# Diagonal Gram tiles in two passes and a transpose instead of three passes, with the row-vector column turned two value pieces later

## The diff under test

For a diagonal tile, low x high is the transpose of high x low. The diagonal groups now run high x high alone into the ring bank, and high x low into a second bank (`cross_bank`, the four banks outside the ring). ScalarE copies both out, GpSimd adds the cross tile to the equal one, TensorE transposes the copied cross tile (float32, four transposes for a group), and VectorE adds the transposed tile (`add_turned`) before it takes the diagonal. A group now holds tiles whose places in `tri` lie evenly apart (`diag_tiles`, for example 0, 1, 7, 6). `COLT_AT` goes from piece 3 to 5 (in the last batch from 2 to 3).

```diff
-    COLT_AT = {False: 3, True: 2}
+    COLT_AT = {False: 5, True: 3}
+        cross_bank = bank[:PM - 1:-1]
+        def diag_tiles(k):
+            m, i0 = k * HB // T, k * HB % T
+            return [i0 + (i if i0 < T // 2 else HB - 1 - i) for i in range(HB)]
+        def diag_at(k):
+            m, tiles = k * HB // T, diag_tiles(k)
+            first, step = tile_at(tiles[0], tiles[0]), tile_at(tiles[1], tiles[1]) - tile_at(tiles[0], tiles[0])
+            return tri[:, m, :].rearrange("p (t f) -> p t f", t=TILES)[:, first:first + (HB - 1) * step + 1:step, :]
+        def cross_at(k):
+            return mask_l[:, 1 + k // HALF, k % HALF * BANK:(k % HALF + 1) * BANK]
 # GpSimd
-                pool.wait_ge(sq_ready, nth(1, b, 0))
+                for k in range(DG):
+                    pool.wait_ge(cross_copied, nth(DG, b, k))
+                    pool.wait_ge(diag_copied, nth(DG, b, k))
+                    nc.gpsimd.tensor_tensor(diag_at(k), diag_at(k), four(cross_at(k)), ALU.add).then_inc(diag_added, 1)
+                pool.wait_ge(sq_ready, nth(2, b, 0))
                 nc.gpsimd.tensor_tensor(nrm[:, :], sq[:, L, :], half_pos[:, :], ALU.pow).then_inc(nrm_ready, 1)
 # ScalarE
                 for k in range(DG):
                     act.wait_ge(full["diag"], nth(DG, b, k))
-                    for i in range(HB):
-                        ins = nc.scalar.activation(tri_at(m, i0 + i, i0 + i, 1), where["diag", k][0][:, i * P:(i + 1) * P], ACT.Copy)
-                    ins.then_inc(diag_copied, 1)
+                    nc.scalar.activation(diag_at(k), four(where["diag", k][0][:, :]), ACT.Copy).then_inc(diag_copied, 1)
+                    act.wait_ge(cross_full, nth(DG, b, k))
+                    nc.scalar.activation(cross_at(k), cross_bank[k][:, :], ACT.Copy).then_inc(cross_copied, 1)
 # VectorE
+                def add_turned(k):
+                    dve.wait_ge(diag_added, nth(DG, b, k))
+                    dve.wait_ge(turned, nth(DG, b, k))
+                    nc.vector.tensor_tensor(diag_at(k), four(cross_bank[k][:, :]), diag_at(k), ALU.add).then_inc(diag_whole, 1)
+                add_turned(0)
+                for k in range(1, DG - 1):
+                    add_turned(k)
+                    squares(k - 1)
                 if not last:
                     statistics(0, b)
                     statistics(1, b)
                 low("v", b, 0, where["v", 0][0])
+                add_turned(DG - 1)
+                squares(DG - 2)
                 dve.wait_ge(nrm_ready, nth(1, b, 0))
 ...
+                low("v", b, 1, where["v", 1][0])
+                squares(DG - 1)
+                dve.wait_ge(sq_ready, nth(2, b, 1))
                 nc.vector.tensor_scalar_mul(col[:, G, :], sq[:, G, :], 0.5).then_inc(col_ready, 1)
-                low("v", b, 1, where["v", 1][0])
 # TensorE
+                def turn(k):
+                    pe.wait_ge(cross_copied, nth(DG, b, k))
+                    for i in range(HB):
+                        last = transpose(cross_bank[k][:, i * P:(i + 1) * P], cross_at(k)[:, i * P:(i + 1) * P])
+                    last.then_inc(turned, 1)
-                        for i in range(HB):
-                            last = gram(m, i0 + i, i0 + i, 1, bank_[:, i * P:(i + 1) * P])
+                        for i, t in enumerate(tiles):
+                            last = gram(m, t, t, 1, bank_[:, i * P:(i + 1) * P], EQUAL)
                         last.then_inc(full["diag"], 1)
+                        if b > 0:
+                            pe.wait_ge(out_ready, nth(T, b - 1, T // 2 + k))
+                        else:
+                            pe.wait_ge(wall_ready, 3)
+                        for i, t in enumerate(tiles):
+                            last = gram(m, t, t, 1, cross_bank[k][:, i * P:(i + 1) * P], CROSS)
+                        last.then_inc(cross_full, 1)
+                        if k > 0:
+                            turn(k - 1)
+                    if (kind, k) == ("v", 1):
+                        turn(DG - 1)
```

More of the change, by code:

```diff
@@ L47 @@
 PASSES = ((HI, HI), (HI, LO), (LO, HI))
+EQUAL, CROSS = ((HI, HI),), ((HI, LO),)
 def gnn_kernel(nc, x, adj, w_lang, w_grav, w_v, w_o, gate_logit, log_sigma, out):
@@ L236, in gnn_kernel @@
         lo_ready = {k: sem(f"{k}_lo") for k in ("v", "h", "z")}
+        cross_full, cross_copied, turned = sem("cross_full"), sem("cross_copied"), sem("turned")
+        diag_added, diag_whole = sem("diag_added"), sem("diag_whole")
         diag_copied, off_done = sem("diag_copied"), sem("off_done")
@@ L341, in tri_at, with four @@
             return tri[:, m, at:at + n * P]
+        def diag_tiles(k):
[7 more added lines that the diff above has]
+            return mask_l[:, 1 + k // HALF, k % HALF * BANK:(k % HALF + 1) * BANK]
+        def four(ap):
+            return ap.rearrange("p (i f) -> p i f", i=HB)
         def masked(m, i):
@@ L648, in batch @@
                     act.wait_ge(full["diag"], nth(DG, b, k))
-                    m, i0 = k * HB // T, k * HB % T
-                    for i in range(HB):
-                        ins = nc.scalar.activation(tri_at(m, i0 + i, i0 + i, 1), where["diag", k][0][:, i * P:(i + 1) * P], ACT.Copy)
-                    ins.then_inc(diag_copied, 1)
+                    nc.scalar.activation(diag_at(k), four(where["diag", k][0][:, :]), ACT.Copy).then_inc(diag_copied, 1)
+                    act.wait_ge(cross_full, nth(DG, b, k))
+                    nc.scalar.activation(cross_at(k), cross_bank[k][:, :], ACT.Copy).then_inc(cross_copied, 1)
                 if not last:
@@ L884, in batch, with squares @@
                 steps[1] = 0
[L886 to L889, removed]
+                def add_turned(k):
+                    dve.wait_ge(diag_added, nth(DG, b, k))
+                    dve.wait_ge(turned, nth(DG, b, k))
+                    nc.vector.tensor_tensor(diag_at(k), four(cross_bank[k][:, :]), diag_at(k), ALU.add).then_inc(diag_whole, 1)
+                def squares(k):
+                    m = k * HB // T
+                    dve.wait_ge(diag_whole, nth(DG, b, k))
+                    for i in diag_tiles(k):
                         ins = nc.vector.scalar_tensor_tensor(masked(m, 0)[:, i * P:(i + 1) * P], tri_at(m, i, i, 1), 1.0, ident[:, :], ALU.mult, ALU.mult,
                                                              accum_out=sq[:, m, i:i + 1])
-                    if m == L:
+                    if k % 2 == 1:
                         ins.then_inc(sq_ready, 1)
+                add_turned(0)
+                for k in range(1, DG - 1):
+                    add_turned(k)
+                    squares(k - 1)
                 if not last:
@@ L998, in free_of, with product @@
                 pe.wait_ge(FREED[kind], nth(COUNT[kind], batch_of(kind, b) + back, k))
-            def product(dst, pairs):
-                n = len(pairs) * len(PASSES)
+            def product(dst, pairs, passes=PASSES):
+                n = len(pairs) * len(passes)
                 at = 0
                 for lhs, rhs in pairs:
-                    for pl, pr in PASSES:
+                    for pl, pr in passes:
                         last = nc.tensor.matmul(dst, lhs(pl), rhs(pr), start=at == 0, stop=at == n - 1)
@@ L1025, in v_piece, with gram @@
                 last.then_inc(full["v"], 1)
-            def gram(m, i, j, n, dst):
+            def gram(m, i, j, n, dst, passes=PASSES):
                 return product(dst, [(lambda p, c=c: zT[m][:, p, c, i * P:(i + 1) * P],
-                                      lambda p, c=c: zT[m][:, p, c, j * P:(j + n) * P]) for c in range(KC)])
+                                      lambda p, c=c: zT[m][:, p, c, j * P:(j + n) * P]) for c in range(KC)], passes)
             def transpose_weights(w, k, where):
@@ L1107, in batch @@
                             pe.wait_ge(lo_ready["z"], nth(ZT, b, (m + 1) * ZT // 2 - 1))
-                        for i in range(HB):
-                            last = gram(m, i0 + i, i0 + i, 1, bank_[:, i * P:(i + 1) * P])
+                        tiles = diag_tiles(k)
+                        for i, t in enumerate(tiles):
+                            last = gram(m, t, t, 1, bank_[:, i * P:(i + 1) * P], EQUAL)
                         last.then_inc(full["diag"], 1)
+                        if b > 0:
[9 more added lines that the diff above has]
+                        turn(DG - 1)
                     if kind == "v":
```

## The program it belongs to

```python
h   = relu(layernorm(x))
z_l, z_g, v = h @ W_lang.T, h @ W_grav.T, h @ W_V.T
zn  = z_l / max(norm(z_l), EPS)
A_l = max(zn @ zn.T, 0) * (1 - eye)
sq  = sum(z_g * z_g, -1)
A_g = exp(-max(sq + sq.T - 2 * z_g @ z_g.T, 0) / (2 sigma^2)) * (1 - eye)
K   = w_l * rownorm(A_l * adj) + (1 - w_l) * rownorm(A_g * adj)
out = x + (K @ v) @ W_O.T
```

## The kernel as it stood

| | us |
|---|---|
| time, median of 3 runs (1257.66 to 1261.35) | 1258.08 |
| the profiled execution's own time | 1260.33 |
| span in the profile | 1258.3 |
| PE busy | 1242.2 (99%) |
| DVE busy | 826.2 (66%) |
| ACT busy | 528.5 (42%) |
| POOL busy | 278.3 (22%) |
| PE's share of the chain that ended last | 87% |

### Profiler output for the unedited kernel

The page is one execution under the profiler, slowest core; times in us unless marked ns, Lnnn a source line. Parts: engine busy times, 40 slices in busy tenths (PEclk is TensorE's granted clock), DMA queues, the critical chain, the costliest instruction groups (busy, mean ns, idle before and its releaser), DMA issues.

```text
span 1258.3 us, 19597 instructions
## 1 busy us (share of the span) xinstructions
PE 1242.2 (99%) x7475; PEld 656.7 (52%) x7475; DVE 826.2 (66%) x2009; ACT 528.5 (42%) x769; POOL 278.3 (22%) x585
## 2 busy tenths in 40 slices
PE   7999999999999999999999999999999999999998
PEld 4464544655446554555446454464544655446653
DVE  4456877377764777457764678747777377763785
ACT  4334355244543445344462434524355244441331
POOL 3013222131402323032230313113221132400000
PEclk9999999999999999999999999999999999999999
DMA  6015478464883559653695437845477364872157
GB/s 251 1 34 134 91 170 184 111 149 96 202 180 106 125 109 204 163 143 81 140 206 161 119 79 159 196 136 139 88 170 188 108 146 96 194 174 74 51 113 190
DMA packets 336926, 171.76 MB, mean 136 GB/s; under 512 B 300864, under 2 KB 300992, under 8 KB 335808
## 3 DMA queue, kind: packets, MB, share of 16 engines
q1 hardware_dynamic: 336832, 170.51, 57.3%
HBM read 79.69 MB, written 16.84 MB: 77 GB/s over the span
## 4 chain that ended last, share of the span: by engine, by line
PE 87%; DVE 5%; DMA 3%; ACT 2%; issue 2%; SPq 0%; POOL 0%; POOLq 0%; ACTq 0%; DVEq 0%
PE bank L1006 64%; PE bank L1141 21%; PE bank L1052 1%; DMA planeT<-plane 1%; ACT mask_g L715 1%; PE bank L993 1%; DMA KT<-in_x_dram 1%; DVE mask_g L861 1%; ACT mask_l L715 0%; ACT mask_l L720 0%; DMA tri<-in_L_gnn_W_O_dram 0%; DVE mask_l L861 0%; DVE mask_g L850 0%; DMA adjm<-in_adj_dram 0%; DVE zT L752 0%
## 5 line engine op out<-in xcount | busy, mean ns | idle before, releaser
L1006 PE MATMUL bank<-zT 128*128 128x128 f16 (+3 forms) x3456 | 380.5, 272 | 0.2 <-DVE tri L911 0.2
L1006 PE MATMUL bank<-hT,W 128*128 128x512 f16 x1536 | 341.1, 379 | 0.0
L1006 PEld LDWEIGHTS bank<-zT 128*128 128x128 f16 x3456 | 258.5, 98 | 124.4 <-DVE tri L911 1.1
L1141 PE MATMUL bank<-v,KT 128*128 128x512 f16 x1152 | 256.1, 379 | 0.2 <-DMA KT<-rows 0.2
L1006 PEld LDWEIGHTS bank<-hT,W 128*128 128x128 f16 x1536 | 150.0, 98 | 179.5 <-issue 0.6
L562 POOL COPY plane<-tri 128x256 uint16<-128x256 uint16 (+3 forms) x182 | 146.0, 839 | 256.9 <-DMA planeT<-plane 217.5
L1141 PEld LDWEIGHTS bank<-v,KT 128*128 128x128 f16 x1152 | 112.3, 98 | 136.2 <-issue 1.8
L720 ACT ACTIVATE mask_l<-mask_l,wr 128x1024 f32<-128x1024 f32 x64 | 73.4, 1146 | 231.7 <-DVE wr L870 231.7
L1006 PE MATMUL bank<-W,hT 128*128 128x512 f16 x768 | 168.4, 379 | 0.0
L752 DVE TENSOR_TENSOR zT<-bank,zT 128x512 f16<-128x512 f32 x128 | 87.4, 687 | 96.1 <-ACT zT L591 96.1
L875 DVE SCALAR_TENSOR_TENSOR mask_l<-mask_g,wr,mask_l 128x1024 f32<-128x1024 f32 x64 | 87.2, 1362 | 52.1 <-ACT mask_l L720 51.5
(11 more groups left out here) (96 smaller groups left out, 1005.1 us busy)
## 6 DMA issues: line engine op xcount, KB each, us to landing
adjm<-in_adj_dram SPq DMA_DIRECT2D x64, 512.0 KB, 3.8
xr<-in_x_dram SPq DMA_DIRECT2D x64, 256.0 KB, 3.0
out_dram<-xr SPq DMA_DIRECT2D x64, 256.0 KB, 2.3
KT<-in_x_dram SPq DMA_DIRECT2D x56, 256.0 KB, 4.3
rows<-row_dram SPq DMA_DIRECT2D x8, 1024.0 KB, 5.5
v<-in_x_dram SPq DMA_DIRECT2D x4, 512.0 KB, 11.9
tri<-in_L_gnn_W_O_dram SPq DMA_DIRECT2D x1, 1024.0 KB, 5.7
tri<-in_L_gnn_W_V_dram SPq DMA_DIRECT2D x1, 1024.0 KB, 8.4
```

The lines of the kernel that those rows point to most:

```text
L1006: last = nc.tensor.matmul(dst, lhs(pl), rhs(pr), start=at == 0, stop=at == n - 1)
L1141: last = nc.tensor.matmul(product_bank(i, last_batch)[:, :], KT_of[i % KN][:, pl, j, :], v[:, pr, j, :], start=at == 0, stop=at == T * len ...
```

## Timing with the edit

The kernel now needs 1.2% more time.

| | before | after |
|---|---|---|
| time, median (range) | 1259.4 (1257.66 to 1261.35) | 1274.99 (1272.26 to 1276.35) |
| span of the profiled execution | 1258.3 | 1270.5 |
| PE busy | 1242.2 | 1234.5 |
| DVE, ACT, POOL busy | 826.2, 528.5, 278.3 | 847.0, 540.3, 313.0 |
| mean granted TensorE clock | 1.000 | 0.994 |

The change makes the kernel slower: ratio 1.0122, 95% interval 1.0107 to 1.0137.

The account below looks back on a forecast made before the run. TensorE, busy 99% of the span, was taken to bound the kernel: 1258.1 - 14.5 (saved work) + 28 (waits in seven batches) + 0.5 (last batch) = 1272 us, range 1248 to 1284.

Parts of the forecast that it names:

- TensorE bounds the kernel, so what it saves counts in full: Diagonal stage: 64 matmuls dropped save 3.6 us, sixteen transposes cost 1.8 us; net 1.8 us a batch.
- The row load goes out 3.4 us later while TensorE comes 1.8 us earlier: Before the off-diagonal pieces: column turned before v5, load issued 6.9 us later at 409.3; slack only 1.2 to 1.6 us.
- About 4 us lost in each of seven batches: Off-diagonal Gram pieces: TensorE waits about 4 us a batch for finishes behind the late row load, 28 us in all.
- The chain behind the load: Row load, x tile behind its 1 MB, VectorE's statistics, then off-diagonal finishes; the first ended 13.5 us after the load's issue.
- The new copies and adds cost nothing, since their engines have room: Diagonal stage: copies and adds run on engines with room, TensorE meets each turn one group late; no wait expected.
- The rival, that the chain behind the load is paced by TensorE and shrinks: After the row load: chain partly paced by TensorE, slack covers the delay, saving alone remains, 1244 us; chance of faster 0.24.
- the 14.5 us: Diagonal stage: forecast net saving of TensorE's work over eight batches, at 1.8 us a batch.
- the wait that the forecast had named: Off-diagonal stage: TensorE waits for ring banks until the first finishes end, about 4 us in each of seven batches.

## Looking back

### Why the prediction was right

**Main cause.** The change saves about 14 us of TensorE's work and loses 27.8 us (in the profiled run, 6.6 of them by a lowered clock) in front of and in the off-diagonal Gram pieces, because the later column holds up SyncE's fixed order: the write of the row vectors waits for the column, and behind it stand the row load and the load of the next batch's x tile 5, whose statistics, layer norm and ReLU come ahead of the last value pieces' exit from their ring banks. One constant shows it: with the changed kernel's row vectors put one x tile later in that order, and all else kept, the time fell from 1275.0 to 1251.8 us, 7.7 us under the kernel before, and the loss from 27.8 to 6.4 us. SyncE's DMA transpose 1 of the next batch moved ahead together with the tile; that the tile matters rests on the chain of waits, which leads through it.

**TensorE bounds the kernel, so what it saves counts in full: right.** The stretch from the first diagonal to the first off-diagonal matmul went from 31.55 to 29.74 us, the 1.8 us that the forecast had from 64 dropped matmuls of 0.057 us and 16 transposes of 0.11 us. In the first batch it was 1.1 us. The forecast had no wait of TensorE for the copies that it transposes; there was one, of 0.5 us.

**The row load goes out 3.4 us later while TensorE comes 1.8 us earlier: close, by two errors that nearly cancel.** Its lead over the off-diagonal pieces fell from 6.0 to 1.4 us, 4.6 where 5.2 was forecast: the load went out 2.8 us later in the batch (28.3 us behind the first diagonal matmul, before 25.5) where 3.4 was forecast. I carried over the 6.9 us from the value piece behind the turned column to the row load as one number; it was 6.4 (405.55 to 411.92). Inside it, ScalarE copied the column 4.4 us after TensorE had turned it, where it had been 1.9, as the copy stood behind an `h` tile whose layer norm was late; against that, SyncE had nothing else left to issue first and the load followed the copy sooner, 2.1 us against 5.1.

**About 4 us lost in each of seven batches: right in size, with another wait and a part in the clock.** From the column of batch 2 to that of batch 3 went 150.98 us before (398.89 to 549.87) and 152.77 us after (405.44 to 558.21); over batches 0 to 6 a batch took 2.3 us more, and with the 1.8 us saved that is 4.1 us lost. The stretches from a batch's first off-diagonal matmul to the next batch's first diagonal one, seven in all, took 836.54 us before and 864.37 after: 27.8 us more, where the forecast had 28. That the total fits so closely is in part luck, as the next sentences and the clock show. The forecast had TensorE stopped by the finish of the first off-diagonal piece at the fifth one. It stopped two pieces earlier, for the banks of value pieces v6 and v7 (17.8 us of recorded waits for those, 1.9 us for finishes). The chain behind the load was the forecast's; its first victim was not.

**The clock: not in the forecast.** The off-diagonal matmuls of 512 columns took 181.5 us where they took 174.9, as the granted clock fell after some of the pauses. That is 6.6 us of the loss in the profiled run. It is the smaller part, and it does not decide the time: that run, at a mean clock of 0.994, took 1272.26 us, and the other three, at 0.997, took 1273.92 to 1276.35.

**The new copies and adds cost nothing, since their engines have room: wrong.** Engines with 25% to 67% busy time can still be late. With the GpSimd and VectorE adds left out the changed kernel took 1261.0 us, 14.0 us less, and the row load followed the turned column by 4.7 us in place of 6.5. What the copies cost was not taken apart. The adds stand ahead of the squares, and those ahead of the next batch's layer norm factors on GpSimd, and that chain ends in the column's copy. With the column moved alone, and none of that work, the kernel took 1278.4 us, 18.4 us more than before; so the move is enough by itself, and the adds come on top of it.

**The rival, that the chain behind the load is paced by TensorE and shrinks: wrong for the changed kernel.** From row load to the end of the first finish it was 13.7 us after and 13.5 us before. What had set that distance was the x tile behind the load: with the tile put ahead of it the distance was 10.7 us.

**Where the load's size comes in.** With an eighth of the bytes the time was 1262.4 us, and x tile 5 landed 4.2 us after its issue in place of 5.9. The loss fell from 27.8 to 16.8 us, and those 11.0 us hold the 6.6 us of the clock. The Trainium skill, DMA: Bandwidth & Descriptors, section "Queues, rings and completion order", has each DMA engine consume a ring's descriptors in order; by that a tile issued behind 1 MB lands later, and the trace agrees with 1.7 us. The 16.8 us that stay are there with the small load too: the tile's load is still issued only 0.8 us ahead of the first off-diagonal piece, before 5.6.

**Why the column was moved at all.** With the diagonal part in and the column left at its place TensorE waits up to 3.2 us for the column in each batch, 24.6 us in all, its value matmuls take 12.1 us more at the lowered clock, and the kernel takes 1281.5 us. Neither place is good while the order of SyncE stays. Of the 14.5 us the best combination here, the changed kernel with the row vectors one x tile later, gets 7.7. Its trace shows where most of the rest is: the stretches from first off-diagonal to next diagonal matmul are 6.4 us longer than before. In batch 2 the fifth off-diagonal piece starts 9.37 us after the first where it was 9.08, and the seventh 13.65 where it was 12.98. These are the pieces that wait for the first finishes, so what is left there is the wait that the forecast had named.

### What to carry to other kernels

When a step is moved later, follow its result into every queue that is issued in a fixed order, and ask what stands behind it there. What the step itself feeds may have slack while its neighbours have none: here the row vectors came 4.6 us later against TensorE at a cost of 6.4 us in seven batches, and with x tile 5 late as well the cost was 27.8. A busy share says nothing about this; the lead of each load over the work that ends up waiting does, and moving the blocked item ahead of the blocking one costs one constant.

### What the runs showed of the hardware

The granted clock can fall after pauses of about 2 to 3 us in an otherwise full TensorE, and the loss can be half of the pause again. With the column left at its place and the diagonal part in, one pause in each of eight batches, 24.6 us in all, brought 12.1 us of slower matmuls; the clock fell at six of the eight. In the changed kernel a pause of 2.05 us (recorded up to 572.85) was followed by this (stretch, its length and PE's busy time in us, granted clock, DMA share, GB/s):

```profile
572.00:574.00 2.00, 1.15 (x4) 0.85 1.08 312
574.00:576.00 2.00, 2.00 (x6) 0.50 0.57 110
576.00:578.00 2.00, 2.00 (x10) 0.80 0.12 21
578.00:582.00 4.00, 4.00 (x23) 1.00 0.69 133
```

0.50 is the lower of the two levels, 1.2 GHz. The length of the recorded pause alone does not decide it: the clock fell after pauses of 1.98, 2.05 and 2.22 us and around one of 3.58, and stayed at 1.00 after pauses of 1.90, 1.97 and 2.21 us in the same trace. The Trainium skill, TensorE: Matmul & The Clock Gate, section "Part 1: The HAM clock gate", names the same two levels of 1.2 and 2.4 GHz, the lower one after idleness; these rows agree.

Recorded pauses understate the loss, as matmul ends are modelled: with the column moved alone PE's waits for VectorE in the Gram stage came to 14.2 us in 27 waits, while the stretches that hold these waits grew by 18.4 us (836.54 to 854.92), and the span by 19.1 us (1258.3 to 1277.4), at full clock.
